# A hybrid block on one core: the expert weights' loads are issued by ScalarE in mid-step instead of by SyncE

## The chip, the core and the metric

The kernel runs on one core of a Trainium2 chip. The metric is the device time of one execution in microseconds. Three runs of the kernel before took 1006.86, 1012.14 and 1016.0 us; the median is 1012.14.

## What is computed

A transformer-like block on x of 16 x 512 tokens with 256 channels. First a mixer: layer norm with a per-sample scale and shift, three projections, causal convolutions of four taps on two of them, a linear recurrence over time, an RMS norm and an output projection, added to x with a per-sample gain. Then a mixture of experts: layer norm, a gate that picks 2 of 8 experts per token, and a two-layer network (256 to 512 to 256, GELU) per expert.

```python
mod = (_silu(L0_c) @ L0_wmod).reshape(L0_c.shape[0], 6, 1, -1)
sa, ca, ga, sb, cb, gb = (mod[:, 0], mod[:, 1], mod[:, 2], mod[:, 3], mod[:, 4], mod[:, 5])
...
h = _layernorm(x, axis=-1) * (1 + ca) + sa
x = x + ga * _L0_attn_ref(h, L0_attn_Wi, ..., L0_attn_Wo)
h = _layernorm(x, axis=-1) * (1 + cb) + sb
x = x + gb * _L0_ffn_ref(h, L0_ffn_ln_gamma, ..., L0_ffn_w2)
# the mixer's recurrence, over time
h = f_t * h + i_t
# the experts
probs = jax.nn.softmax(logits, axis=-1)
rw, sel = jax.lax.top_k(probs, K)
h = jax.nn.gelu(jnp.einsum('nc,efc->enf', xf, w1), approximate=False)
y = jnp.einsum('enf,ecf->enc', h, w2)
```

## The kernel before

The program is written by hand for the five engines, each with its own instruction sequence, and tied together by semaphores. It has three parts: a setup, the attention phase of 16 steps with a lead-in and a tail, and the experts' phase.

**The attention phase.** One sample (512 tokens, J = 4 tiles of 128) is one unit of work. It passes through the steps in a software pipeline: in step t the sample n = t+2 is normalised for the first time, a = t+1 is projected and convolved, b = t finishes its recurrence and its output projection, c = t-1 gets its second norm and its gate scores, and d = t-2 is scattered. Each engine has a function `step(t, s)` with s = t % 2, which holds its part for all these samples in a fixed order; `steps` runs the first and last steps as straight code and those between in a loop, two per pass. `has(n)` asks whether the sample exists; `final(n)` whether it is the last. A `Count` is a semaphore that is raised a fixed number of times per step; `stage_lo.wait(sp, b)` waits until POOL has raised stage_lo for sample b.

Scattered means: the rows of a sample's tokens (256 values, token number, expert picks, two probabilities and 256 gains) are written by POOL to the DRAM tensor `sorted_x`, where the rows of an expert lie together. There are 2*J = 8 such scatters per sample (L646), each of 128 rows. The rows lie in the two buffers `h2[0]` and `h2[1]`; ScalarE's `normalise` (L729) for sample c writes into a buffer whose scatters of sample c-2 must have landed (`wait_scattered`, L774). The gains in these rows are loaded by SyncE from `mod_rows` (`gain_rows`, L559), after the same scatters and before POOL's first scatter of that sample (`gain_in.wait(pool, d)`, L657). POOL does this first scatter ahead of the shift of c's second norm (L688) and of the residual addition (L695). PE's transposes of c (L1259) wait for L688.

**The expert weights.** They are brought into SBUF during the attention phase, one sixteenth per step: a load of 128 x 1024 fp32 from `w12` into the single buffer `w_stage`; ScalarE writes the high fp16 half to WEH (L790) and scales `w_stage` in place (L792); POOL writes the rest to WEL (L707), between its sixth and seventh scatter, and raises `stage_lo`. Only then may `w_stage` be loaded again. WEH and WEL are read in the experts' phase.

**SyncE's program.** In step t of the kernel before it issues, in this order: the load of x for sample t+3 (L536), the load of `w_stage` for sample t+1 (L543) behind the waits on stage_lo(t) and stage_in(t), the broadcast of the attention gain to `mod_ga` (L546) behind attn_ok(t), which VectorE raises with L961, the broadcast to `mod_cs` (L553) behind h2_ok(t-1), which POOL raises with L688 of the same step, the store of x for sample c to `out` (L567), and the gain rows for sample c (L559). An engine's queue is in order: a wait holds all that is behind it.

**ScalarE's program** in step t: padding and the high half of the projections' input (L754, L758), L762, the gate's SiLU (L735), a square (L722), the high half of u (L770), the normalisation of c (L729), the first tap of the convolution (L785), L790 and L792 behind stage_in, then tanh and SiLU (L740 to L748), copies of c's transposes (L800) and the first normalisation of n (L807).

POOL's L638 computes the RMS factors, once per step, right behind VectorE's L918 and PE's sums (L1233). VectorE's L926 scales c's second norm; it needs L729. VectorE's L865 makes the low half of the projections' input, which PE's first projection (L1179 with WPH) waits for.

The experts' phase (from L1281) works through 71 blocks of 256 rows.

Of the kernel before, what the change touches and what calls it, by code (L numbers as in the profile page):

```python
# [22 lines left out]
P = 128  # L23
# [42 lines left out]
def build(nc, x, wi, wf, wg, conv_i, conv_f, conv_f_rows, gnorm, wo, gamma, beta, gate, w12, c_t, wmod, out):  # L66
    with ExitStack() as ctx:
# [9 lines left out]
        def count(name, per, lead=0):  # L77
            return Count(sem(name), per, lead)
# [325 lines left out]
        w_stage = place(at, [STAGE])  # L404
# [59 lines left out]
        ga_in, cs_in, stage_in = count("ga_in", 16), count("cs_in", 16), count("stage_in", 16)  # L464
        stage_scaled, stage_lo = count("stage_scaled", 2), count("stage_lo", 1)
# [45 lines left out]
        def has(n):  # L511

            return not isinstance(n, int) or 0 <= n < B

        def wait_scattered(eng, n, parity):

            if has(n):
                eng.wait_ge(scattered[parity], n * (16 * J) + (2 - parity) * 16 * J)

        def final(n):  # L520

            return isinstance(n, int) and n == B - 1
# [5 lines left out]
        with nc.Block() as block:  # L528

            @block.sync  # L530
            def _(sp):
                def step(t, s):
                    n, a, b, c = t + 2, t + 1, t, t - 1
                    if has(t + 3):
                        x_in.wait(sp, n)
                        sp.dma_start(X[:, bass.ds((t + 3) * J, J), :],  # L536
                                     x[bass.ds((t + 3) * T, T), :].rearrange("(j p) c -> p j c", p=P)
                                     ).then_inc(x_in.sem, 16)
                    if has(a):

                        stage_lo.wait(sp, b)
                        stage_in.wait(sp, b)
                        sp.dma_start(w_stage, w12[bass.ds(a * P, P), :]).then_inc(stage_in.sem, 16)  # L543
                        attn_ok.wait(sp, b)
                        ga_in.wait(sp, b)
                        sp.dma_start(mod_ga, mod_rows[bass.ds(a, 1), 0:C].to_broadcast([P, C])  # L546
                                     ).then_inc(ga_in.sem, 16)

                    def scale_rows():

                        h2_ok.wait(sp, b - 1)
                        cs_in.wait(sp, b - 1)
                        sp.dma_start(mod_cs.rearrange("p q c -> p (q c)"),  # L553
                                     mod_rows[bass.ds(b, 1), C:3 * C].to_broadcast([P, 2 * C])
                                     ).then_inc(cs_in.sem, 16)

                    def gain_rows(rows, k, signal):

                        sp.dma_start(rows[:, :, GAIN:ROW],  # L559
                                     mod_rows[bass.ds(k, 1), 3 * C:4 * C].unsqueeze(1).to_broadcast([P, J, C])  # L560
                                     ).then_inc(signal, 16)

                    if has(b):
                        scale_rows()
                    if has(c):
                        x1_ok.wait(sp, c)
                        sp.dma_start(out[bass.ds(c * T, T), :].rearrange("(j p) c -> p j c", p=P),  # L567
                                     X[:, bass.ds(c * J, J), :]).then_inc(stored, 16)
                        if not final(c):
                            wait_scattered(sp, c - 2, 1 - s)  # L570
                            gain_in.wait(sp, c - 1)
                            if isinstance(c, int) and c == 1:
                                sp.wait_ge(spare_out, 16 * 6)
                            gain_rows(h2[1 - s], c, gain_in.sem)
                    if final(b):
                        u_lo.wait(sp, b)
                        ssq_ok.wait(sp, b)
                        gain_rows(h2_last, b, last_gain)

                sp.dma_start(X[:, J:2 * J, :], x[T:2 * T, :].rearrange("(j p) c -> p j c", p=P)  # L580
                             ).then_inc(x_in.sem, 16)
                empty = [sorted_x[E * REGION + n * BLK:E * REGION + (n + 1) * BLK, :].rearrange("(s p) c -> p s c", p=P)
                         for n in range(2)]
                sp.dma_start(empty[0], spare_rows).then_inc(spare_out, 16)
                sp.dma_start(empty[1][:, :, 0:TOKEN], spare_rows[:, :, 0:TOKEN]).then_inc(spare_out, 16)
                sp.dma_start(empty[1][:, :, TOKEN:PICK + 1], other_tag).then_inc(spare_out, 16)
                sp.dma_start(empty[1][:, :, P1:ROW], spare_rows[:, :, P1:ROW]).then_inc(spare_out, 16)
                for n in range(2):
                    sp.dma_start(out[N + n * BLK:N + (n + 1) * BLK, :].rearrange("(s p) c -> p s c", p=P),
                                 spare_rows[:, :, 0:C]).then_inc(spare_out, 16)  # L590
                steps(sp, step, ahead=4, behind=2)
                sp.wait_ge(padding_ok, 1 + SUB)
                sp.wait_ge(free_ok, 1)
                for e in range(0, E, 2):
                    first = sp.value_load(free_i[0:1, e:e + 1], min_val=0, max_val=E * REGION - BLK)
                    sp.dma_start(sorted_x[bass.ds(first, BLK), :].rearrange("(s p) c -> p s c", p=P),
                                 padding).then_inc(padded, 16)
                sp.wait_ge(padded, 16 * E)
                sp.wait_ge(stored, 16 * B)
# [117 lines left out]
            def _(act):  # L717
# [6 lines left out]
                def step(t, s):  # L724
                    n, a, b, c, d = t + 2, t + 1, t, t - 1, t - 2
# [37 lines left out]
                    if has(b):  # L763
                        for m in range(M):
                            silu_g(m)
                        square(b, 1)
                        for m in range(M):
                            u_ok.wait(act, b, m + 1)
                            o_ok.wait(act, b - 1)
                            nc.scalar.activation(uh[:, m], sg[:, m], ACT.Copy, scale=S).then_inc(u_hi.sem, 1)  # L770
                    if has(c) and not final(c):
                        off2_ok.wait(act, c)
                        rstd2.wait(act, c)
                        wait_scattered(act, c - 2, 1 - s)  # L774
                        if isinstance(c, int) and c == 1:
                            act.wait_ge(spare_out, 16 * 6)
                        for j in range(J):
                            normalise(j)
# [756 lines left out]
```

## Time and profile before

| | |
|---|---|
| median of three runs | 1012.14 us |
| the profiled execution | 1012.4 us |
| its span, from the first to the last instruction | 1009.7 us |
| mean granted TensorE clock | 0.917 |
| PE busy | 845.1 us, 84% |
| VectorE (DVE) busy | 727.7 us, 72% |
| POOL busy | 530.4 us, 53% |
| ScalarE (ACT) busy | 406.1 us, 40% |
| moved by DMA | 139.22 MB, mean 138 GB/s |

The page is one profiled execution. Busy times are sums over the whole span; the attention phase ends at about 588 us, and the experts' phase fills the rest. Of the span's 40 slices each is 25.2 us long. A row of the timeline gives start and length of an instruction (or of several alike, merged), and in brackets how long the engine was idle before it and what ended that. DMA issues of SyncE and ScalarE stand as SPq and ACTq.

### The profile page before, as it was taken

How to read it: one execution, taken by the hardware profiler on the slowest of the kernel's cores; microseconds unless marked ns; L12 is line 12 of the kernel's file. 1: busy time of each engine (PE TensorE's matmuls, PEld its weight loads, DVE VectorE, ACT ScalarE, POOL GpSimd, SP SyncE). 2: the span in 40 equal slices, each digit the busy share in tenths (PEclk: the TensorE clock that was granted, in tenths of full speed). 3: DMA queues.
4: the chain of work that ended last, by engine and by line, in shares of the span. 5: the costliest groups of instructions: out<-in, count | busy, mean ns of one | idle time of the engine just before them, and what ended most of it. 6: DMA issues, size and time to landing. Idle time of an engine off the chain costs nothing. (4 is left out here: it accounts for less than half of the span.)

```text
span 1009.7 us, 24352 instructions
## 1 busy us (share of the span) xinstructions
PE 845.1 (84%) x6272; PEld 631.4 (63%) x6273; DVE 727.7 (72%) x2252; ACT 406.1 (40%) x721; POOL 530.4 (53%) x418
## 2 busy tenths in 40 slices
PE   4699969779797887979754059999999999999995
PEld 3355545445455454535434048998899999999984
DVE  4669968778788787878667436767677777777674
ACT  3266645455555555556332022332233333332321
POOL 1034555765567655666444605655565555555555
PEclk9799989889999899989875579999999999999998
DMA  4511356444544345534455646777777777777675
GB/s 147 155 30 53 119 151 161 141 117 151 161 156 143 119 151 161 148 131 119 120 141 189 251 156 130 141 141 136 140 145 134 150 132 146 136 146 133 133 136 68
DMA packets 108462, 139.22 MB, mean 138 GB/s; under 512 B 10240, under 2 KB 93440, under 8 KB 108432
## 3 DMA queue, kind: packets, MB, share of 16 engines
q1 hardware_dynamic: 57344, 65.41, 25.2%
q0 software_dynamic: 30688, 52.45, 24.5%
q10 hardware_dynamic: 20400, 21.02, 6.9%
q8 instruction: 11, 0.18, 0.1%
q14 instruction: 19, 0.16, 0.1%
HBM read 72.15 MB, written 66.69 MB: 138 GB/s over the span
## 5 line engine op out<-in xcount | busy, mean ns | idle before, releaser
L1349 POOL DMA_INDIRECT out_x<-arena x142 | 227.9, 1605 | 199.9 <-DMA out_x<-arena 82.1
L646 POOL DMA_INDIRECT sorted_x<-arena x128 | 130.1, 1016 | 113.5 <-DMA arena<-mod_rows 65.7
L1491 PE MATMUL bank<-WEH,arena 128*128 x568 | 154.9, 273 | 0.7 <-DVE arena L1433 0.7
L1475 PE MATMUL bank<-arena,WEH 128*128 128x256 f16 x568 | 155.2, 273 | 0.0
L1476 PE MATMUL bank<-arena,WEH 128*128 128x256 f16 x568 | 155.3, 273 | 0.0
L1477 PE MATMUL bank<-arena,WEL 128*128 128x256 f16 x568 | 155.2, 273 | 0.0
L1493 PE MATMUL bank<-WEH,arena 128*128 x568 | 154.8, 273 | 0.0
L1492 PE MATMUL bank<-WEL,arena 128*128 x568 | 154.8, 273 | 0.0
L1389 ACT ACTIVATE arena<-bank 128x512 f32<-128x512 f32 x142 | 82.8, 597 | 116.8 <-PE bank L1477 93.6
L1379 ACT ACTIVATE arena<-bank 128x512 f16<-128x512 f32 x71 | 42.4, 597 | 187.0 <-PE bank L1462 187.0
L1179 PE MATMUL bank<-arena,WFH 128*128 128x512 f16 x256 | 102.6, 401 | 0.0
L1180 PE MATMUL bank<-arena,WFH 128*128 128x512 f16 x256 | 102.3, 400 | 0.0
L1181 PE MATMUL bank<-arena,WFL 128*128 128x512 f16 x256 | 101.6, 397 | 0.0
L1433 DVE SCALAR_TENSOR_TENSOR arena<-arena 128x512 f16<-128x512 f32 x142 | 91.1, 682 | 0.0
L1429 DVE TENSOR_SCALAR arena<-arena 128x512 f16<-128x512 f32 x142 | 62.9, 462 | 37.2 <-ACT arena L1389 36.7
L1179 PE MATMUL bank<-arena,WPH 128*128 128x512 f16 x128 | 52.9, 413 | 28.7 <-DVE arena L865 28.7
L1259 PE MATMUL bank<-ident,arena 128*128 128x128 f32 x128 | 25.4, 364 | 58.4 <-POOL arena L688 43.5
L1443 DVE SCALAR_TENSOR_TENSOR arena<-bank,arena 128x256 f32<-128x256 f32 x142 | 62.2, 479 | 15.6 <-PE bank L1493 11.1
L729 ACT ACTIVATE arena<-X,arena 128x256 f32 (+1 forms) x64 | 33.2, 589 | 94.2 <-DMA sorted_x<-arena 87.6
L1462 PE MATMUL bank<-ident,arena 128*128 128x128 f32 x284 | 43.6, 277 | 27.2 <-DMA arena<-sorted_x 27.2
L974 DVE SCALAR_TENSOR_TENSOR arena<-bank,conv_s,arena 128x511 f32<-128x511 f32 (+2 forms) x96 | 65.8, 740 | 0.6
L638 POOL TENSOR_TENSOR arena<-arena,minus_half 128x4 f32<-128x4 f32 x16 | 16.6, 1034 | 84.9 <-DVE arena L918 84.9
(202 smaller groups left out, 1908.6 us busy)
## 6 DMA issues: line engine op xcount, KB each, us to landing
arena<-sorted_x ACTq DMA_DIRECT2D x71, 260.0 KB
arena<-sorted_x SPq DMA_DIRECT2D x71, 256.0 KB
X<-in_x SPq DMA_DIRECT2D x16, 512.0 KB, 11.7
arena<-in_w SPq DMA_DIRECT2D x16, 512.0 KB, 3.9
out_x<-X SPq DMA_DIRECT2D x16, 512.0 KB, 6.9
arena<-mod_rows SPq DMA_DIRECT2D x16, 512.0 KB, 11.9
arena<-mod_rows SPq DMA_DIRECT2D x16, 256.0 KB, 5.2
sorted_x<-arena SPq DMA_DIRECT2D x5, 516.0 KB, 7.1
```

The lines of the kernel that those rows point to most:

```text
L646: pool.indirect_dma_start(sorted_x, bass.IndirectOffsetOnAxis(ap=slots_b[s][:, i:i + 1], axis=0), buffer[:, i % J], None).then_inc(scatter ...
L1179: nc.tensor.matmul(dst, wh, hh[r][:, k, first:first + T], start=i == 0, stop=False)
L1180: nc.tensor.matmul(dst, wh, hl[r][:, k, first:first + T], start=False, stop=False)
L1181: last = nc.tensor.matmul(dst, wl, hh[r][:, k, first:first + T], start=False, stop=i == len(ways) - 1)
L1349: pool.indirect_dma_start(out, bass.IndirectOffsetOnAxis(ap=index[s][:, t:t + 1], axis=0), yo[s][:, t], None, compute_op=ALU.add).then_inc ...
L1433: nc.vector.scalar_tensor_tensor(flat(gl[s][:, 2 * n:2 * n + 2]), flat(gel[s][:, 2 * n:2 * n + 2]), S, flat(gh[s][:, 2 * n:2 * n + 2]), AL ...
L1475: nc.tensor.matmul(dst, WEH[:, cols], xh[s][:, m], start=m == 0, stop=False)
L1476: nc.tensor.matmul(dst, WEH[:, cols], xl[s][:, m], start=False, stop=False)
L1477: last = nc.tensor.matmul(dst, WEL[:, cols], xh[s][:, m], start=False, stop=m == M - 1)
L1491: nc.tensor.matmul(dst, gh[r][:, f, tok], WEH[:, cols], start=f == 0, stop=False)
L1492: nc.tensor.matmul(dst, gh[r][:, f, tok], WEL[:, cols], start=False, stop=False)
L1493: last = nc.tensor.matmul(dst, gl[r][:, f, tok], WEH[:, cols], start=False, stop=f == FC - 1)
```

## The change

In SyncE's step the load of `w_stage` goes, with the two waits ahead of it. In ScalarE's step a load of `w_stage` comes between L770 and the normalisation of c. It is for sample b = t and waits for stage_lo(t-1). Before, the load for sample t was issued in step t-1. The load's consumers (L790 and L792, in step t) stay where they are. Line numbers between the two places are lower by three in the changed kernel: L546, L553, L559, L567 of SyncE become L543, L550, L556, L564, POOL's L638, L646 and L688 become L635, L643 and L685, and ScalarE's L729 and L770 become L726 and L767.

```diff
@@ -538,9 +538,6 @@
                                      ).then_inc(x_in.sem, 16)
                     if has(a):
 
-                        stage_lo.wait(sp, b)
-                        stage_in.wait(sp, b)
-                        sp.dma_start(w_stage, w12[bass.ds(a * P, P), :]).then_inc(stage_in.sem, 16)
                         attn_ok.wait(sp, b)
                         ga_in.wait(sp, b)
                         sp.dma_start(mod_ga, mod_rows[bass.ds(a, 1), 0:C].to_broadcast([P, C])
@@ -768,6 +765,9 @@
                             u_ok.wait(act, b, m + 1)
                             o_ok.wait(act, b - 1)
                             nc.scalar.activation(uh[:, m], sg[:, m], ACT.Copy, scale=S).then_inc(u_hi.sem, 1)
+                    if has(b):
+                        stage_lo.wait(act, c)
+                        act.dma_start(w_stage, w12[bass.ds(b * P, P), :]).then_inc(stage_in.sem, 16)
                     if has(c) and not final(c):
                         off2_ok.wait(act, c)
                         rstd2.wait(act, c)
```

On SyncE, the last step ahead of the loop (t = 3) reads before, with the load of x, the load of `w_stage` (arena<-in_w), the two broadcasts, the store and the gain rows:

```order
L536 DMA X<-in_x 128x4x256 [waits x_in]
L543 DMA arena<-in_w 128x1024 [waits stage_in,stage_lo]
L546 DMA arena<-mod_rows 128x256 [waits ga_in,attn_ok]
L553 DMA arena<-mod_rows 128x512 [waits cs_in,h2_ok]
L567 DMA out_x<-X 128x4x256 [waits x1_ok]
L559 DMA arena<-mod_rows 128x4x256 [waits gain_in,scattered0]
```

and after the change:

```order
L536 DMA X<-in_x 128x4x256 [waits x_in]
L543 DMA arena<-mod_rows 128x256 [waits ga_in,attn_ok]
L550 DMA arena<-mod_rows 128x512 [waits cs_in,h2_ok]
L564 DMA out_x<-X 128x4x256 [waits x1_ok]
L556 DMA arena<-mod_rows 128x4x256 [waits gain_in,scattered0]
```

One row is gone, with the waits on stage_in and stage_lo; the first wait behind the load of x is now the one on attn_ok.

On ScalarE, the middle of the same step reads before, from the high half of u to the scaling of the weights:

```order
L770 ACTIVATE arena<-arena 128x512 [waits o_ok,u_ok] x2
L729 ACTIVATE arena<-X,arena 128x256 [waits scattered0,rstd2,off2_ok]
L729 ACTIVATE arena<-X,arena 128x256 x3
L785 ACTIVATE arena<-bank,bias,conv_s 128x512 [waits sq_ok,u_ok,projected] x2
L790 ACTIVATE WEH<-arena 128x1024 [waits stage_in]
```

and after the change:

```order
L767 ACTIVATE arena<-arena 128x512 [waits o_ok,u_ok] x2
L770 DMA arena<-in_w 128x1024 [waits stage_lo]
L726 ACTIVATE arena<-X,arena 128x256 [waits scattered0,rstd2,off2_ok]
L726 ACTIVATE arena<-X,arena 128x256 x3
L785 ACTIVATE arena<-bank,bias,conv_s 128x512 [waits sq_ok,u_ok,projected] x2
L790 ACTIVATE WEH<-arena 128x1024 [waits stage_in]
```

The load stands six instructions ahead of the one that reads it, and its wait on stage_lo stands ahead of the normalisation. The other engines' sequences are the same.

## Rows read from the trace of the kernel before

**Rows 1.** The page's second part: busy tenths of PE in 40 slices.
```profile
PE   4699969779797887979754059999999999999995
```

**Rows 2.** Waits: engine, line, releaser: us in total, times, longest us.
```profile
ACT arena L729 <- DMA sorted_x<-arena: 87.6, 13, 12.3
...
POOL sorted_x L646 <- DMA arena<-mod_rows: 65.7, 9, 8.7
...
PE bank L1259 <- POOL arena L688: 43.5, 10, 6.5
```

**Rows 3.** Timeline of SyncE's queue: start us, length us, line, what.
```profile
258.68 0.34 SPq L543 DMA_DIRECT2D arena<-in_w  x1
...
261.45 0.39 SPq L559 DMA_DIRECT2D arena<-mod_rows  x1
```

**Rows 4.** Timeline of ScalarE, 258 to 272 us.
```profile
258.90 1.23 ACT L770 ACTIVATE arena<-arena 128x512 f16<-128x512 f32 x2
267.79 2.08 ACT L729 ACTIVATE arena<-X,arena 128x256 f32 x4 [7.66 <-DMA sorted_x<-arena]
...
271.10 1.05 ACT L790 ACTIVATE WEH<-arena 128x1024 f32 x1
```

**Rows 5.** Timeline of POOL, 256 to 276 us.
```profile
256.16 2.14 POOL L707 TENSOR_TENSOR WEL<-arena,WEH 128x1024 f32 x1
...
260.04 1.05 POOL L646 DMA_INDIRECT sorted_x<-arena  x1 [0.32 <-issue]
264.13 1.04 POOL L638 TENSOR_TENSOR arena<-arena,minus_half 128x4 f32<-128x4 f32 x1 [3.04 <-DVE arena L918]
...
273.76 1.08 POOL L646 DMA_INDIRECT sorted_x<-arena  x1 [6.21 <-DMA arena<-mod_rows]
274.87 2.35 POOL L688 TENSOR_TENSOR arena<-arena 128x1024 f32<-128x1024 f32 x1
```

**Rows 6.** Windows: length, busy us of five engines, PEclk, DMA share, GB/s.
```profile
244.25:244.50 0.25, 0.25 (x3) 0.13 (x2) 0.25 (x1) 0.25 (x1) 0.25 (x1) 1.00 0.44 165
258.00:260.00 2.00, 2.00 (x6) 0.76 (x5) 1.91 (x4) 1.69 (x3) 1.55 (x2) 0.50 0.19 41
...
264.00:266.00 2.00, 2.00 (x21) 1.79 (x20) 1.83 (x10) 0.00 (x0) 1.04 (x1) 1.00 1.04 375
...
278.00:280.00 2.00, 2.00 (x8) 0.87 (x7) 1.77 (x9) 1.43 (x3) 1.83 (x2) 0.55 0.00 0
```

**Rows 7.** Timeline of PE: three gaps and what ended them.
```profile
127.90 0.39 PE L1179 MATMUL bank<-arena,WPH 128*128 128x512 f16 x1 [1.73 <-DVE arena L865]
...
257.28 0.39 PE L1179 MATMUL bank<-arena,WPH 128*128 128x512 f16 x1 [2.11 <-DVE arena L865]
...
277.37 1.16 PE L1259 MATMUL bank<-ident,arena 128*128 128x128 f32 x8 [3.73 <-POOL arena L688]
```

**Rows 8.** Timeline of POOL: L638 of other steps, and one scatter.
```profile
107.38 1.01 POOL L638 TENSOR_TENSOR arena<-arena,minus_half 128x4 f32<-128x4 f32 x1 [9.58 <-DVE arena L918]
...
133.20 1.04 POOL L638 TENSOR_TENSOR arena<-arena,minus_half 128x4 f32<-128x4 f32 x1 [1.39 <-DVE arena L918]
...
236.21 1.04 POOL L638 TENSOR_TENSOR arena<-arena,minus_half 128x4 f32<-128x4 f32 x1 [6.68 <-DVE arena L918]
...
242.06 1.08 POOL L646 DMA_INDIRECT sorted_x<-arena  x1 [2.43 <-DVE arena L926]
...
518.82 1.04 POOL L638 TENSOR_TENSOR arena<-arena,minus_half 128x4 f32<-128x4 f32 x1 [1.39 <-DVE arena L918]
```

**Rows 9.** The page's sixth part: KB each, median us from issue to landing.
```profile
arena<-in_w SPq DMA_DIRECT2D x16, 512.0 KB, 3.9
...
arena<-mod_rows SPq DMA_DIRECT2D x16, 512.0 KB, 11.9
```

**Rows 10.** Timeline of VectorE: the scaling L926 in two steps.
```profile
269.90 1.23 DVE L926 TENSOR_TENSOR arena<-arena 128x1024 f32<-128x1024 f32 x1 [1.16 <-ACT arena L729]
...
528.88 1.23 DVE L926 TENSOR_TENSOR arena<-arena 128x1024 f32<-128x1024 f32 x1 [9.19 <-ACT arena L729]
```

## The prediction

> **What bounds the kernel now.** I read the page's slices first. PE is at 9 tenths in nearly every slice of the second half, the experts' phase, which the change does not touch; in the first half it varies between 5 and 9 [rows 1]. So the first half has room. The table of waits comes next, since it says who holds whom there: ScalarE's normalisation (L729) waits for POOL's scatters to land, 87.6 us in 13 times, and POOL's first scatter of a step waits 65.7 us in 9 times for a load from mod_rows; PE's transposes (L1259) then wait 43.5 us for POOL's L688 [rows 2]. These are three links of one chain, and the timelines of one step (t = 6 to 7) show it.
>
> SyncE issues its six DMAs in a burst that starts at 258.68, just behind the end of POOL's L707 (256.16 + 2.14 = 258.30) [rows 3, 5]. That is the wait on stage_lo ahead of the weight load: everything behind it in SP's program, the gain rows (L559, at 261.45) above all, waits with it. The gain rows land 11.9 us after issue (median) [rows 9], and POOL's scatter starts at 273.76 after 6.21 us of idling for them [rows 5]. L688 stands behind the scatter (274.87, 2.35 us), and PE stands still for 3.73 us until it is done [rows 5, 7]. The other link: the last scatter is issued at 260.04 into the same burst, and ScalarE's L729 is let go at 267.79, after 7.66 us [rows 4, 5]. Of that, only 1.16 us reaches VectorE, whose L926 was waiting [rows 10]. The DMA engines are full in that stretch (share 1.04 at 264 to 266) [rows 6].
>
> The period of a step I read from POOL's L638, one per step: 133.20 (t = 3) and 518.82 (t = 15) are twelve steps apart [rows 8], 385.6 us, or 32.1 us each.
>
> **What a step costs without the wait for the gain rows.** The trace holds such steps. From 236.21 (t = 6) to 264.13 (t = 7) is 27.9 us [rows 5, 8]: there PE had been slow, the gain rows had landed by then, and the 2.43 us ahead of the scatter at 242.06 ended with VectorE's L926, not with a DMA. The first step with all its scatters, from 107.38 to 133.20 (t = 2), took 25.8 us [rows 8]. The two differ by the clock: PE's gap of 2.11 us before 257.28 was followed by a granted clock of 0.50 (1.2 GHz) in 258 to 260, while the clock had stayed full behind the gap of 1.73 us before 127.90 [rows 6, 7]. Behind the 3.73 us gap it was 0.55 in 278 to 280 [rows 6, 7].
>
> **What is removed.** From SyncE: the waits on stage_lo and stage_in and the weight load itself. SP's next step is then the wait on attn_ok(t) (VectorE's attention scaling, in mid-step), and behind it the wait on h2_ok (L688) ahead of the mod_cs load. So the store and the gain rows go out right behind L688, some 9 us after L638: at about 246 in the step from 236.21, where they went out at 261.45 [rows 3, 8]. With 12 us to land they are there at 258, while the scatter that needs them is not due before 270 (242.06 lies 5.9 us behind 236.21, so 264.13 and 5.9) [rows 8]. The wait of 65.7 us goes whole, with some 12 us to spare, and the X load (two steps ahead of its use), mod_cs and mod_ga are likewise in time. What is late next is VectorE, with the chain of scale (L926), shift (L688, on POOL), taps, statistics and picks: in the step from 236.21 it started as soon as PE's sums were there, and it still handed PE the operand of L1179 only at 257.28, 2.11 us late [rows 7]. That step is therefore my model of the new one: 27.9 us.
>
> **What is added.** ScalarE gets 16 DMA issues behind L770, each as long as SP's 0.34 us [rows 3], 5.5 us in all. They fall where it idles for the scatters (7.66 us here), so I count nothing; without that cover they would cost their own length. It gets a wait on stage_lo(t-1). L707 ended at 258.30 and L770 at 258.90 + 1.23 = 260.13 [rows 4, 5], 1.8 us later, in a step of exactly the new length. The wait costs nothing; behind it stand the normalisation, the convolution's first tap and the weight scaling, and VectorE's taps wait for those.
>
> The load itself is issued at about 260.2 and needed by L790, which comes 3.3 us behind the start of L729 (271.10 against 267.79) [rows 4]. With L729 let go at 264, that is 267.3: 7 us for a load whose median was 3.9 us [rows 9], as first of its burst. Bounds: 0 below, and 5 us of waiting above if it took the 11.9 us of the gain rows. I take 0, since only the last two scatters are under way beside it. The upper end needs contention as in today's burst, so it belongs to rival 3; one us of it per step is in the range.
>
> **The scatters' landing.** A scatter by itself is short: the one begun at 242.06 had its data moved by 244.5, 2.4 us later [rows 6, 8]. Now SP's burst (gain rows, store and X load of 512 KB each, and two smaller ones) no longer lies on the last two, only the weights' 512 KB. L729 should be let go before 265, and the 1.16 us of VectorE go. Bounds: the full 1.16 us per step stay if nothing is gained, up to 0 left. I take all gone.
>
> The Trainium skill speaks against this part. "DMA: Bandwidth & Descriptors", section "Issuing engines are not separate DMA queues", says that DMAs of all issuing engines share the same 16 DMA engines, and that another issuing engine saves only its own issue time. By that rule alone the sum would be 16 issues off SP's queue, which nobody waits for, and the time would stay near 1012. The rows show a wait that depends on when the gain rows are issued, not on whose queue carries them; the rule holds for the bytes, and what it says of contention is rival 2 below; the time by the rule is rival 4, with its chance.
>
> **Sum.** Twelve steps (t = 3 to 14) at 27.9 us are 335.0 us, against 385.6: minus 50.6. Behind them, the end of the attention phase: in step 15 VectorE's L926 waits 9.19 us for ScalarE (until 528.88) [rows 10], again for scatters in a burst. Bounds 0 and minus 9.2; I take minus 5, because the weight load and the scatters still share that stretch. The profiled execution took 1012.4 us (its span is 1009.7), beside a median of 1012.1. 1012.4 - 50.6 - 5 = **956.8 us**.
>
> **Rivals.**
> 1. The clock stays up as well. If PE's remaining gap per step is like the 1.73 us one, the steps take 25.8 us as at t = 2: 12 x 25.8 = 309.8, minus 75.8, and with minus 5 behind them **932**. For it: that step had the same work. Against it: it is straight code, and ten of the twelve steps run in the loop, where the gap was 2.11 us with nothing else late. [...]
> 2. Only the gain rows' wait goes. The traffic is moved, not less: the burst now runs from some 10 us into the step, under scatters 2 to 8, and if they queue up, L729 is let go as late as now. Then 1.16 us per step come back: 27.9 + 1.2 = 29.1, 12 x 29.1 = 349, minus 36.4, nothing at the end: **976**. For it: the share of 1.04 [rows 6].
> 3. Slower. The queue of scatters built up under the burst is worse than now. The longest wait of L729 so far was 12.3 us [rows 2]. If every step had it, L729 would be let go 12.3 - 7.7 = 4.6 us later than in the step shown, VectorE's L926 would lie 1.2 + 4.6 = 5.8 us late instead of 1.2, and the weight load would be late with it: 27.9 + 5.8 = 33.7 per step, 12 x 33.7 = 404: plus 19, **1031**. It decides from 4.2 us of lateness per step (32.1 - 27.9) on. Against it: there is free time on the DMA engines in each step (share 0.00 at 278 to 280) [rows 6], and a longer step gives the queue more of it to drain.
> 4. No change: something I don't see, another wait of SP or POOL, holds the step at 32 us: **1012**. Against it: the step from 236.21 was 27.9 long with every other wait in place.
>
> **How the numbers follow.** Forecast 0.50, rival 1: 0.18, rival 2: 0.20, rival 3: 0.06, rival 4: 0.06. A difference under 1% is about what a measurement of this kernel cannot tell from none. Faster by over 1%: 0.50 + 0.18 + 0.20 = 0.88; within: 0.06; slower: 0.06. The range starts 2 us under rival 1, at 930, and ends at 990: rival 2 with its weight load late by one more us in each of twelve steps (976 + 12, rounded up). It holds the forecast and rivals 1 and 2, 0.88 of the chance; rivals 3 and 4 stay outside.
>
> **What would show it.** In the profile of the changed kernel: SP's L556 (the gain rows) issued right behind POOL's L685, and no wait of POOL's L643 for mod_rows; PE's gap at L1259 gone or under 1 us; L638's counterpart (L635) about 28 us apart from t = 3 on; one stretch of clock 0.5 per step, behind the gap before the first projection; L726 on ScalarE let go within 4 us of the last scatter; no idle time of ScalarE before L790. If the steps are 26 apart with a full clock, rival 1 holds; if L726 still idles 6 us or more, rival 2; and if L790 waits for its load for over 3 us or POOL still waits for mod_rows, my reading of the chain is wrong.

## The result, and the profile after

The changed kernel takes 949.07 us (median of four runs, 948.44 to 954.0), the kernel before 1012.73 beside it: a ratio of 0.939, with a 95% interval of 0.933 to 0.944 (here and below the ratio comes from all runs of both kernels, not from the two medians). The forecast was 956.8 and the range 930 to 990.

The profiled execution took 948.4 us, its span is 946.6, against 1009.7. The 63.1 us between the spans are found with POOL's RMS line, L638 before and L635 after, once per step:

```profile
134.66 1.04 POOL L635 TENSOR_TENSOR arena<-arena,minus_half 128x4 f32<-128x4 f32 x1 [1.39 <-DVE arena L918]
...
461.57 1.04 POOL L635 TENSOR_TENSOR arena<-arena,minus_half 128x4 f32<-128x4 f32 x1 [1.39 <-DVE arena L918]
```

The first row is t = 3, the last t = 15. The twelve steps take 461.57 - 134.66 = 326.9 us, or 27.2 each, where they took 385.6 [rows 8]: minus 58.7. From t = 15 to the end it is 946.6 - 461.6 = 485.0, where it was 1009.7 - 518.8 = 490.9: minus 5.9. Ahead of t = 3 the changed kernel is 1.5 us longer (134.66 against 133.20).

The page's slices of the changed kernel, to be laid beside [rows 1]:

```profile
PE   4699998989899898999730799999999999999995
...
PEclk9699999999999999999755799999999999999998
```

PE's sevens and sixes in the first half have become eights and nines; the second half is as it was. One window over the twelve steps, first of the kernel before, shows what comes nearest to bounding them now (length, busy us of PE, PEld, DVE, ACT and POOL, clock, DMA share, GB/s):

```profile
133.20:518.80 385.60, 317.52 (x1881) 190.59 (x1879) 306.33 (x1022) 201.86 (x364) 229.67 (x190) 0.90 0.48 141
```

and the same twelve steps of the changed kernel:

```profile
134.70:461.60 326.90, 298.05 (x1880) 183.58 (x1879) 303.01 (x1022) 201.27 (x364) 231.18 (x191) 0.96 0.59 166
```

VectorE does nearly the same work in both, but was busy for 79% of the stretch before and is for 93% now: it is nearest to a bound, at 303.0 / 12 = 25.3 us per step (0.9 of them are the holds described below). PE is busy for 91%, part of it at the lower clock. PE's busy time fell by 19.5 us for the same matmuls, since less of it ran at the lower clock (granted clock 0.96 instead of 0.90).

The waits (engine, line, releaser: us in total, times, longest us), to be laid beside [rows 2]:

```profile
ACT arena L726 <- DMA sorted_x<-arena: 66.7, 13, 6.6
...
POOL arena L685 <- DVE arena L926: 20.2, 13, 3.2
...
DVE arena L926 <- ACT arena L726: 9.5, 8, 3.2
...
ACT WEH L790 <- DMA arena<-in_w: 1.4, 1, 1.4
...
PE bank L1259 <- POOL arena L685: 0.9, 1, 0.9
```

POOL's 65.7 us for mod_rows are gone; no row names it any more. PE's 43.5 us for L688 have shrunk to 0.9. ScalarE still waits for the scatters in 13 steps, as before, 5.1 us each where it was 6.7, but less of it reaches VectorE: 9.5 us, where the kernel before had

```profile
DVE arena L926 <- ACT arena L729: 30.9, 9, 9.2
```

SyncE's queue shows why POOL no longer waits:

```profile
226.82 0.34 SPq L550 DMA_DIRECT2D arena<-mod_rows  x1
227.59 0.41 SPq L564 DMA_DIRECT2D out_x<-X  x1
228.39 0.38 SPq L556 DMA_DIRECT2D arena<-mod_rows  x1
```

and POOL around them:

```profile
222.18 1.08 POOL L643 DMA_INDIRECT sorted_x<-arena  x1 [0.54 <-issue]
224.15 2.35 POOL L685 TENSOR_TENSOR arena<-arena 128x1024 f32<-128x1024 f32 x1 [0.89 <-DVE arena L926]
```

L685 ends at 226.50, and 1.9 us later the gain rows (L556) are issued, 10.2 us behind the step's RMS line (218.20). Before, they went out 25.2 us behind it (236.21 to 261.45) [rows 3, 8]. The page's DMA issues (KB each, median us from issue to landing), for [rows 9]:

```profile
arena<-in_w ACTq DMA_DIRECT2D x16, 512.0 KB, 4.3
...
arena<-mod_rows SPq DMA_DIRECT2D x16, 512.0 KB, 11.3
```

Neither load has become faster: the gain rows still take over 11 us, they are only issued earlier.

**What was not expected: two kinds of step.** The RMS line comes at 163.69, 189.20, 218.20, 243.71, 272.47, 297.98, 326.44, 351.95, 381.17: 25.5 and 29.0, 25.5 and 28.8, 25.5 and 28.5, 25.5 and 29.2. The first of the twelve steps is 29.0 long, the last three 28.0, 25.4 and 27.0, so five are short and seven are longer. VectorE of a long step, and of the short one behind it:

```profile
194.42 1.23 DVE L926 TENSOR_TENSOR arena<-arena 128x1024 f32<-128x1024 f32 x1 [0.64 <-ACT arena L726]
195.85 2.35 DVE L968 TENSOR_TENSOR arena<-arena,edge 128x6 f32<-128x6 f32 x1 [0.20 <-ACT arena L785]
...
222.75 1.22 DVE L926 TENSOR_TENSOR arena<-arena 128x1024 f32<-128x1024 f32 x1
224.02 0.17 DVE L968 TENSOR_TENSOR arena<-arena,edge 128x6 f32<-128x6 f32 x1
```

and POOL's shift of the long step:

```profile
195.82 2.35 POOL L685 TENSOR_TENSOR arena<-arena 128x1024 f32<-128x1024 f32 x1 [1.70 <-DVE arena L926]
```

L968 adds the edges of the convolutions, 6 elements per partition. At 224.02 it takes 0.17 us: it started 0.13 us ahead of POOL's L685 (224.15). At 195.85 it starts 0.03 us behind POOL's L685, because L785 was 0.20 us late, and both end together, 2.35 us later. The same happens at 250.26, 304.25, 358.97 and 440.09, each within 0.03 us behind a start of L685. The taps behind it (L974) are then 2.2 us late. (The long steps from 134.66 and from 381.17 have no such hold: L968 takes 0.17 us in them.)

The Trainium skill has this rule ("SBUF — State Buffer", section "Who interferes with whom"): VectorE and GpSimd share a port pair in SBUF that is a lock; a VectorE operation with two SBUF inputs and a GpSimd operation that reads SBUF exclude each other, and whichever is second waits for the end of the first. The rows agree: the held L968 reads two tensors in SBUF. L974, which reads PSUM and one tensor of SBUF, ran its 0.75 us beside POOL's L692 in the step of 189.20, with 0.10 us between their starts.

ScalarE's L745 waits 2.88 us for these taps, L800 stands behind it, PE stands still for 1.80 us until L800 is done, and its clock drops. First PE's timeline of that step:

```profile
203.30 2.16 PE L1272 MATMUL bank<-gate_c,arena 128*128 128x8 f32 x16 [1.80 <-ACT arena L800]
205.31 0.59 PE L1179 MATMUL bank<-arena,WFH 128*128 128x512 f16 x1
205.69 0.63 PE L1180 MATMUL bank<-arena,WFH 128*128 128x512 f16 x1
```

then the windows of the same stretch:

```profile
204.00:206.00 2.00, 2.00 (x14) 1.57 (x14) 1.97 (x9) 1.65 (x4) 0.43 (x2) 0.72 0.82 73
206.00:208.00 2.00, 2.00 (x6) 0.86 (x5) 2.00 (x5) 0.63 (x1) 1.80 (x2) 0.50 0.90 102
```

At clock 0.50 (1.2 GHz) the matmuls stand some 0.4 us apart. Six of them, from 205.31 to 207.82, take 2.5 us in place of 1.3, the spacing being 0.22 at full clock. 2.2 us of hold and 1.2 of clock are 3.4 of the 3.5 us by which this step exceeds a short one. So my first theory was that the hold makes the long steps. The two long steps without one already speak against it; experiments 5 and 6 test it.

### The profile page after: what moved, and what is told of

The parts are those of the page before. It is cut to its first block and busy times, and to the rows that moved or that the text cites. A ratio compares the mean times of both kernels' runs of the same rounds, so it can differ in the third digit from the quotient of the medians.

```text
span 946.6 us, 24337 instructions
## 1 busy us (share of the span) xinstructions
PE 829.0 (88%) x6272; PEld 626.6 (66%) x6273; DVE 726.8 (77%) x2252; ACT 406.2 (43%) x721; POOL 533.6 (56%) x418
## 5 line engine op out<-in xcount | busy, mean ns | idle before, releaser
L643 POOL DMA_INDIRECT sorted_x<-arena x128 | 131.9, 1030 | 44.6 <-issue 43.8
L1181 PE MATMUL bank<-arena,WFL 128*128 128x512 f16 x256 | 98.6, 385 | 0.0
L1179 PE MATMUL bank<-arena,WFH 128*128 128x512 f16 x256 | 98.6, 385 | 0.0
L1180 PE MATMUL bank<-arena,WFH 128*128 128x512 f16 x256 | 98.5, 385 | 0.0
L1429 DVE TENSOR_SCALAR arena<-arena 128x512 f16<-128x512 f32 x142 | 65.0, 473 | 41.6 <-ACT arena L1389 41.0
L1462 PE MATMUL bank<-ident,arena 128*128 128x128 f32 x284 | 43.6, 277 | 26.8 <-DMA arena<-sorted_x 26.8
L974 DVE SCALAR_TENSOR_TENSOR arena<-bank,conv_s,arena 128x511 f32<-128x511 f32 (+2 forms) x96 | 65.8, 741 | 0.6
L726 ACT ACTIVATE arena<-X,arena 128x256 f32 (+1 forms) x64 | 33.2, 589 | 73.3 <-DMA sorted_x<-arena 66.7
L1411 DVE SCALAR_TENSOR_TENSOR arena<-bank,arena 128x512 f16<-128x512 f32 x71 | 48.9, 688 | 17.7 <-ACT arena L1379 17.4
L1491 PEld LDWEIGHTS bank<-WEH,arena 128*128 128x128 f16 x568 | 55.6, 98 | 8.9 <-issue 2.3
## 6 DMA issues: line engine op xcount, KB each, us to landing
X<-in_x SPq DMA_DIRECT2D x16, 512.0 KB, 12.4
arena<-mod_rows SPq DMA_DIRECT2D x16, 512.0 KB, 11.3
```

What stands on the lines that cost most here:

```text
L643: pool.indirect_dma_start(sorted_x, bass.IndirectOffsetOnAxis(ap=slots_b[s][:, i:i + 1], axis=0), buffer[:, i % J], None).then_inc(scatter ...
L1179: nc.tensor.matmul(dst, wh, hh[r][:, k, first:first + T], start=i == 0, stop=False)
L1180: nc.tensor.matmul(dst, wh, hl[r][:, k, first:first + T], start=False, stop=False)
L1181: last = nc.tensor.matmul(dst, wl, hh[r][:, k, first:first + T], start=False, stop=i == len(ways) - 1)
L1491: nc.tensor.matmul(dst, gh[r][:, f, tok], WEH[:, cols], start=f == 0, stop=False)
```

## The experiments

**1. Put the wait back on SyncE, and nothing else.** The load stays on ScalarE.

```diff
                     if has(a):
+                        stage_lo.wait(sp, b)
                         attn_ok.wait(sp, b)
```

> The changed kernel with SyncE's wait on stage_lo(t) put back, but without the load behind it: SyncE's other transfers go out as late as before, while ScalarE still loads the weights. My theory (the gain rows behind that wait are what cost the time): POOL's first scatter waits for the gain rows again, 5 us or more in most steps, and the kernel takes 990 to 1012 us. The rival (what helped is that the weight load moved to a quieter time or to another queue): it stays below 965 us.

Measured: 1029.37 us, ratio 1.014 (1.010 to 1.017). The waits:

```profile
ACT arena L727 <- DMA sorted_x<-arena: 94.5, 13, 13.6
...
POOL sorted_x L644 <- DMA arena<-mod_rows: 82.2, 12, 9.3
...
PE bank L1260 <- POOL arena L686: 55.6, 12, 7.8
...
ACT WEH L791 <- DMA arena<-in_w: 33.3, 7, 6.9
```

The three waits of [rows 2] are back. With them the whole gain is gone: it hung on the one wait in SyncE's program. The kernel is even slower than before, by more than was expected. Here the weight load meets the late burst (in one step it is issued at 201.43, amid SyncE's transfers from 198.55 to 201.91), and ScalarE waits 33.3 us for it at L791. That is the contention "as in today's burst" that the prediction left to rival 3. The time is also near rival 3's 1031, but by chance: POOL's wait for the gain rows, back at 82.2 us, is no part of rival 3.

**2. Leave the load on SyncE, but put it last.** The kernel before, with its three lines behind the gain rows.

```diff
                     if has(a):
-                        stage_lo.wait(sp, b)
-                        stage_in.wait(sp, b)
-                        sp.dma_start(w_stage, ...)
                         attn_ok.wait(sp, b)
...
                             gain_rows(h2[1 - s], c, gain_in.sem)
+                    if has(a):
+                        stage_lo.wait(sp, b)
+                        stage_in.wait(sp, b)
+                        sp.dma_start(w_stage, ...)
```

> The kernel before with the weight load kept on SyncE's queue and its two waits, but placed last in SyncE's step, behind the gain rows. My theory (order in SyncE's program, not the queue that carries the load): within 1% of the changed kernel, 940 to 958 us. The load of x for the next step stands behind it now and is late by some us, which costs nothing since it is used two steps later. The rival (ScalarE's queue matters by itself): over 970 us.

Measured: 956.35 us, ratio 0.940 (0.938 to 0.943), beside 0.939 of the change. So ScalarE's queue has no part in the gain that could be measured; the order in SyncE's program makes it.

**3. Only the store and the gain rows ahead of the wait.** The kernel before, with these two at the head of SyncE's part for a; weight load, mod_ga and mod_cs stay behind stage_lo.

```diff
+                    if has(c):
+                        x1_ok.wait(sp, c)
+                        sp.dma_start(out[...], X[...])
+                        if not final(c):
+                            ...
+                            gain_rows(h2[1 - s], c, gain_in.sem)
                     if has(a):
                         stage_lo.wait(sp, b)
```

> The kernel before with only the store of x and the gain rows moved, to a place ahead of the wait on stage_lo; the weight load and the two broadcasts stay behind it, on SyncE. My theory: the wait for the gain rows goes, and the last scatters of a step meet a burst of four transfers instead of six, so 945 to 965 us. The rival by which the burst upon the last scatters was the main cost (ScalarE's wait of 87.6 us): over 980 us, with that wait near what it was.

Measured: 968.2 us, ratio 0.954 (0.951 to 0.957), three us above the upper end of what was expected. POOL's wait for mod_rows is gone, as after the change, but ScalarE's wait for the scatters is not eased:

```profile
ACT arena L729 <- DMA sorted_x<-arena: 83.2, 13, 7.8
...
DVE arena L926 <- ACT arena L729: 21.9, 11, 5.8
```

The gain rows, with the store, make three quarters of the gain (4.6 of 6.1%). The rest fits the transfers that still start together at the end of a step here, under the last scatters; no run moves them alone.

**4. Nearly no bytes in the weight load.** The change, but from the second sample on only 64 of the 1024 columns are loaded, and the scaling is by 1.0; the rest of those weights is left out.

```diff
-                        act.dma_start(w_stage, w12[bass.ds(b * P, P), :])
+                        w = STAGE if isinstance(b, int) and b == 0 else 64
+                        act.dma_start(w_stage[:, 0:w], w12[bass.ds(b * P, P), 0:w])
```

> The changed kernel with 64 of the 1024 columns of the weights loaded per step behind the first step (the rest of the buffer keeps old values, and ScalarE scales by 1): what the load itself costs beside the last scatters. My theory now: those scatters land late partly because of it, so ScalarE's wait at L726 shrinks from 5.1 us per step to 3.5 or less, VectorE's small addition L968 then starts well ahead of POOL's L685 and no longer takes 2.35 us in every second step, and the kernel takes 925 to 942 us. The rival (the scatters are late by SyncE's burst or by themselves): no change, 945 to 953 us.

Measured: 936.8 us, ratio 0.923 (0.920 to 0.926), against 0.939. The load's bytes cost some 1.6% of the time before. The scatters still keep ScalarE waiting for 4.5 us per step, more than was expected:

```profile
ACT arena L726 <- DMA sorted_x<-arena: 58.8, 13, 6.1
...
DVE arena L927 <- ACT arena L726: 6.1, 6, 2.1
```

L969 (L968 of the change) is held once here, at 427.50, instead of five times. Its two longest steps, 28.4 and 28.5 us, have no hold. Load, lateness and hold mostly shrink together here, and the run doesn't part them.

**5. Take away the hold.** ScalarE's L785 stands ahead of the normalisation, and VectorE adds the edges ahead of L926, so that L968 no longer follows L926, which starts POOL's L685. This is more than the hold alone: ScalarE's order changes as well.

```diff
                     if has(b):
                         attend()
+                    if has(a):
+                        edges()
                     if has(c):
                         scale_h2()
                     if has(a):
-                        edges()
```

> The changed kernel with VectorE's small addition L968 taken out of the race with POOL's L685: ScalarE makes the convolution's first tap (L785) ahead of the normalisation, and VectorE does L968 ahead of the scaling of c instead of behind it. All work is the same. My theory (L968 starts 0.03 us behind POOL's L685 in every second step, is held for its 2.35 us, and a stretch of half clock follows): no L968 over 0.2 us, steps of 25.5 to 26.5 us throughout, 925 to 938 us. The rival (the long steps come from the scatters' late landing or from PE's clock by itself): steps still alternate between 25.5 and 29 us, 943 to 953 us.

Measured: 944.71 us, ratio 0.929 (0.925 to 0.933). That is slower than expected. L968 takes 0.15 or 0.16 us in every step, and yet the steps are 24.5 to 30.0 us long. The difference to the change is under one per cent, so the two were run once more, side by side.

**6. Both again on one chip.** First the change itself:

> The changed kernel once more, beside the next two on the same chip: a ratio of 0.934 to 0.944 to the kernel before.

Measured: 951.4 us, 0.938 (0.935 to 0.940). Then experiment 5:

> The kernel with L968 ahead of the scaling once more, since its gain over the changed kernel was smaller than expected and came from another set of runs. If L968's hold costs anything that the clock and the scatters' landing don't take back: 0.5 to 1.2% under the changed kernel on this chip. If nothing: within 0.3% of it.

Measured: 946.18 us, 0.932 (0.930 to 0.935). The edit is worth 0.55%, some 5 us; what makes them was not taken apart. VectorE waits more for ScalarE with it, 15.3 us at L926 against 13.3. The second profile of the change says more on the question. In it L968 is held in one of the twelve steps (at 438.65) instead of five, and the steps are as long: 325.9 us against 326.9.

```profile
134.20:460.10 325.90, 295.14 (x1881) 180.89 (x1879) 294.20 (x1022) 200.68 (x364) 230.81 (x190) 0.97 0.60 166
```

They still come in two kinds, 28.4 and 25.9 us here, neither with a hold:

```profile
162.03:190.40 28.37, 25.59 (x159) 15.22 (x157) 24.64 (x86) 16.86 (x31) 19.45 (x17) 0.94 0.70 174
190.40:216.26 25.86, 23.95 (x160) 15.01 (x158) 24.44 (x86) 17.13 (x31) 19.15 (x16) 1.00 0.70 166
```

VectorE has the same work in both (24.6 and 24.4 us); of these two the long one has a mean clock of 0.94. In the long step PE begins its first projection late, behind L865:

```profile
183.68 0.61 PE L1179 MATMUL bank<-arena,WPH 128*128 128x512 f16 x1 [2.37 <-DVE arena L865]
...
211.09 0.39 PE L1179 MATMUL bank<-arena,WPH 128*128 128x512 f16 x1 [1.91 <-DVE arena L865]
```

The first of these matmuls takes 0.61 us, at the low clock, the one of the short step 0.39. In the long step L926 had waited 1.33 us for ScalarE's L726, in the short one not at all. A long step of experiment 5 (187.13 to 215.89, 28.8 us) reads alike: L926 waits 1.60 us until 193.36, L865 stands behind it on VectorE, and then

```profile
209.31 0.60 PE L1180 MATMUL bank<-arena,WPH 128*128 128x512 f16 x1 [2.58 <-DVE arena L865]
```

So the first theory falls: the hold is one way to be late, and not needed. Nor is the low clock. The first of the twelve steps of the same profile is long at full clock, and L926 waits in it:

```profile
134.17:162.03 27.86, 24.11 (x160) 14.88 (x158) 24.31 (x86) 16.88 (x31) 19.44 (x16) 1.00 0.50 169
```

```profile
140.95 1.23 DVE L926 TENSOR_TENSOR arena<-arena 128x1024 f32<-128x1024 f32 x1 [2.60 <-ACT arena L726]
```

What the long steps share is a late L726 (the scatters). In this profile and that of experiment 5, L926 waits 0.8 to 3.1 us for it in every step of over 26.5 us. Where the clock stays full and nothing is held, the step exceeds 25.5 us by about that wait, to within 0.6 us; where the clock falls behind a stop of PE, it exceeds it by another 1.4 to 1.9 (the last of the twelve steps left out, since it differs in its work).

**7. Thin weights and no hold.** Edits of 4 and 5 together (with what 4 leaves out).

> L968 ahead of the scaling and 64 of 1024 columns of the weights loaded per step (ScalarE scales by 1, the buffer keeps old values). If the load beside the last scatters only costs time through L968's hold: the same as with L968 moved alone, 0.926 to 0.934 of the kernel before. If it also delays the scaling L926 and brings on the half clock: 0.910 to 0.922, and L926 waits for ScalarE less than 8 us in all.

Measured: 933.51 us, 0.920 (0.917 to 0.923). Beside 946.18 on the same chip that is 1.3% for the load's bytes with no hold in either kernel. VectorE's wait for ScalarE at the scaling falls from 15.3 to 6.7 us in all, as expected. So the load beside the last scatters has a price of its own.

**8. The load behind the normalisation.** Same bytes, issued when the last scatters have landed.

```diff
-                    if has(b):
-                        stage_lo.wait(act, c)
-                        act.dma_start(w_stage, ...)
                     if has(c) and not final(c):
                         ...
                             normalise(j)
+                    if has(b):
+                        stage_lo.wait(act, c)
+                        act.dma_start(w_stage, ...)
```

> The changed kernel with the weight load issued by ScalarE behind the normalisation instead of ahead of it: the last scatters have landed by then, so the load no longer lies beside them, but only the first tap (1.4 us) stands between it and its use. My theory: ScalarE waits 2 to 3 us at L790 in every step, VectorE does not (it has its taps), the normalisation is let go about 1 us earlier, L968 gets ahead of L685, and the kernel takes 930 to 945 us. The rival (ScalarE's wait at L790 is passed on to tanh and PE): 955 us or more.

Measured: 933.7 us, 0.918 (0.913 to 0.923). ScalarE now waits for the load itself, 1.0 us per step where 2 to 3 were expected, and the kernel is still faster than the change, about as fast as with thin weights:

```profile
ACT arena L726 <- DMA sorted_x<-arena: 60.2, 13, 7.5
...
ACT WEH L790 <- DMA arena<-in_w: 13.1, 13, 2.6
...
DVE arena L926 <- ACT arena L726: 8.6, 5, 2.8
```

No L968 is held. A wait of 1 us per step at L790 costs less than the traffic under the last scatters.

**9. The gain rows earlier still.** The change, with the store and the gain rows ahead of attn_ok and h2_ok (the same move as in 3).

> The changed kernel with the store of x and the gain rows at the head of SyncE's step, ahead of the waits on attn_ok and h2_ok: SyncE's burst lies in the first third of a step, the scatters follow it. If the burst under the scatters is what makes the last ones land late: ScalarE's wait at L726 falls below 4 us per step and the kernel takes 930 to 942 us. If their lateness comes from the scatters themselves and the weight load: within 1% of the changed kernel, 943 to 955 us.

Measured: 928.01 us, 0.915 (0.910 to 0.920). SyncE's queue of one step:

```profile
186.16 0.39 SPq L541 DMA_DIRECT2D arena<-mod_rows  x1
...
194.19 0.40 SPq L536 DMA_DIRECT2D X<-in_x  x1
195.44 0.41 SPq L547 DMA_DIRECT2D out_x<-X  x1
```

In the changed kernel mod_cs, store, gain rows and the load of x go out as one burst (L550, L564, L556 above, and L536 at 229.17). Here the gain rows (L541) start as soon as the last scatter has landed, 0.03 us behind the start of ScalarE's L726 (186.13), and the three transfers of 512 KB are spread over 9.3 us. Of the twelve steps eleven are 25.4 to 25.7 us long, and the last, the only one with a held L968, is 27.2. ScalarE's wait for the scatters is 57.4 us in 13, not below the 4 us per step expected, but no longer over 4.7 in any of them.

**10. Both edits, 5 and 9.**

> The two preceding edits together, as a candidate for a better kernel. If they act on different things, both gains: 920 to 935 us. If L968's hold is all there is to get, the same as with L968 moved alone, within 0.5%.

Measured: 923.05 us, 0.909 (0.905 to 0.914): faster than both kernels, and some 3% below the change (0.909 against 0.939). Beside experiment 9 on the same chip it is 0.6% (0.909 against 0.915), so the place of the store and the gain rows makes most of it. The twelve steps, in one window:

```profile
133.62:439.21 305.59, 286.16 (x1881) 180.10 (x1879) 290.65 (x1022) 202.58 (x362) 231.77 (x190) 0.99 0.58 176
```

ScalarE waits 39.4 us in 13 for the scatters, and VectorE's L926 waits for ScalarE in three steps only, 4.5 us in all.

A step is 25.5 us, and VectorE is busy for 95% of it. Its busy time is 12.4 us below that of the change's profile, 11 of them the five holds. This is the bound the change was heading for, 290.7 / 12 = 24.2 us per step. With VectorE's work as it is, a better order of DMAs could bring 305.6 - 290.7 = 15 us more in these twelve steps at the most, by my estimate.

## Why the prediction was right, and where it was not

**The mechanism was right.** That everything behind the wait on stage_lo "in SP's program" waits with it, the gain rows above all, is shown: experiment 1 takes the gain away with the wait alone, experiment 2 gets it without ScalarE's queue. Rival 4 fell with these. The Trainium skill's rule that spoke for it ("DMA: Bandwidth & Descriptors", section "Issuing engines are not separate DMA queues") isn't broken: experiment 2 agrees that the issuing engine is worth nothing by itself, and the landing time of the gain rows hardly changed (11.9 to 11.3 us); only their time of issue did.

**The step was mis-sized, though the term looked safe.** I took twelve steps at 27.9 us, minus 50.6; it was 27.2, minus 58.7. The model step of 27.9 us (236.21 to 264.13) had one gap and one low stretch of clock, and I gave all twelve the same. In truth five of the twelve are 25.5 us, which is rival 1's step with its full clock, and the others 27.0 to 29.2. These are close to rival 2's step of 29.1, and much of its mechanism is in them: L726 is let go late, L926 waits for it, and the clock falls once; the hold of L968 was in nobody's account. The runs show where the long ones come from: the scatters land late (experiments 4, 8 and 9 ease that, and all have fewer long steps), VectorE with them, and in most of them the clock drops behind a stop of PE. The hold, where there is one, seems to take the place of other lateness: without it the steps of experiment 6 were as long, with L926 waiting 13.3 us in place of 9.5; no edit shows it. In the step behind, L926 has no wait at all (222.75 above). Why they alternate was seen and not explained. So rival 1 held for five steps, and the mean of 27.2 lies between its 25.8 and rival 2's 29.1. That it came so near the forecast's 27.9, which was the length of one step only (381.17 to 409.14), is in part luck.

**The tail was right**: minus 5 taken, minus 5.9 measured. It was a choice between 0 and 9.2, so the agreement proves little. L926's wait there is 3.16 us where it was 9.19 [rows 10], which fits.

**"L729 should be let go before 265", within 4 us of the last scatter, failed.** ScalarE and POOL of the changed kernel, first POOL's last scatter:

```profile
214.92 1.14 POOL L643 DMA_INDIRECT sorted_x<-arena  x1 [0.31 <-issue]
```

then ScalarE:

```profile
215.40 0.34 ACTq L770 DMA_DIRECT2D arena<-in_w  x1
220.49 2.08 ACT L726 ACTIVATE arena<-X,arena 128x256 f32 x4 [4.60 <-DMA sorted_x<-arena]
...
223.79 1.05 ACT L790 ACTIVATE WEH<-arena 128x1024 f32 x1
```

5.6 us pass from the start of the last scatter's issue to L726. I had worked from a scatter without a queue, and from the end of its data (2.4 us), not from the moment it lets anyone go, which comes later (here the DMA share is 0.00 for the last half microsecond before L726). Besides, the scatters of a step now run behind a burst issued from 198.34 to 200.88, and the last two beside the weight load. That is what rival 2 said of the traffic; its price was wrong, since most of the lateness is hidden: L926 waits 9.5 us in all, where I had let it lose 1.16 us in each step under rival 2 and nothing in the forecast; and in five steps the clock never fell. The 1.16 us was itself one step's: over the whole kernel before, L926 waits 30.9 us in nine steps, so more was gained here than I had counted.

**"I take 0" for the weight load was wrong in its reason and small in its sum.** The issue (0.34 us) and the wait on stage_lo cost nothing, and L790 doesn't wait beyond the first sample, as forecast. But "only the last two scatters are under way beside it" was read from the load's side alone. From the scatters' side the load costs 1.3% without holds (experiment 7 against 6), some 13 us in all, or 1 us per step. The range had room for that, the forecast had not.

**Of the signs to look for**, these came: the gain rows right behind L685, no wait for mod_rows, PE's wait at L1259 under 1 us, no idle time at L790 (but for 1.41 us in the first step). These did not: steps 28 apart, one low-clock stretch in each, L726 within 4 us. L726 idled for 4.3 to 6.6 us, around the 6 us I had named as the mark of rival 2, so that mark didn't tell the two apart: what matters is L926.

**Still open.** A gap of 2.58 us on PE before 209.31 in experiment 5 was followed by a clock of 0.50; one of 2.54 us before 370.44 in the same run was not (clock 1.00 in the three windows from 368 to 374). Which gap brings the clock down could not be told from these runs. In the tail, POOL idles for 7.13 us with no releaser shown, at 491.94 in the changed kernel; with the gain rows issued early it is 2.41 us (experiment 9). Neither was tried by itself.

## What to carry to other kernels

In an in-order queue, price a wait by what stands behind it, not by what it guards: here a wait for a buffer that nobody missed held back the rows that POOL missed, and moving that load behind them gave 6% or more, whichever engine issued it. Then look at what the transfers meet in their new place: 512 KB beside the last scatters cost over 1%, and nothing that could be measured a few microseconds later. A period read from one good step is a guess between kinds of step; look for the engine whose busy time is the floor (VectorE's 24.2 us here, holds left out), and ask how often the steps will reach it.

## What the runs showed of the hardware

- A VectorE operation on 128 x 6 elements with two inputs in SBUF takes 0.16 us, and 2.35 us when it starts up to 0.03 us behind a tensor_tensor of GpSimd on 128 x 1024: it ends with it. Started 0.13 us ahead of it, or 0.02 us in experiment 4 (194.10 against 194.12), it pays nothing. It was held in five steps of one execution of the change and in one of another, and the twelve steps together were equally long: the stretch with five holds had less idle time on VectorE (326.9 - 303.0 = 23.9 us, against 325.9 - 294.2 = 31.7).
- PE's clock rose and fell with the steps, without any change in the work: mean 1.00 in five of the twelve steps after the change, 0.92 to 0.94 in the other seven. The mean of the twelve steps was 0.96 or 0.97 after the change and 0.99 in experiment 10.
- After the start of its issue, the last of eight indirect scatters (128 rows each) took 5.6 us until it let L726 go with over 2 MB of other transfers in the same step. One in a step of the kernel before, with nothing beside it, had moved its data after 2.4 us [rows 6, 8]; the two times end at different points.
- Gain rows of 512 KB, broadcast from one DRAM row in pieces of 1 KB, land 11.3 us after issue, or 8.8 when spread from the other loads (experiment 9), where the same amount of weights takes 4.3 us. The two loads meet different traffic, so these runs don't say how much of that is the broadcast.
